# A first chunk with its order of work changed: attend's second half, a query unit, and the splitting of the value and key weights

## The chip, the cores and the metric

One core of one Trainium2 chip runs the whole program in one launch. The metric is device time in microseconds (us) from the start to the end of an execution. TensorE (PE) does the matmuls; VectorE (DVE), ScalarE (ACT) and GpSimd (POOL) do the rest, and SyncE (SP) issues nearly all transfers. Each engine works through its own list of instructions in the order written, and waits on semaphores where the list says so.

## The reference

A layer of attention followed by a routed feed-forward part, over 2048 tokens of 128 numbers, in float32. The attention has 16 heads; queries and keys of 16 numbers a head go through a feature map of second order (1, x, products of x), so that causal attention is linear: a running state of keys times values serves all earlier tokens.

```python
qf, kf = taylor_exp(q), taylor_exp(k)
A = jnp.tril(jnp.einsum('bhnf,bhmf->bhnm', qf, kf))
y = jnp.einsum('bhnm,bhme->bhne', A, v)
z = 1.0 / (jnp.einsum('bhlf,bhlf->bhl', qf, jnp.cumsum(kf, axis=2)) + EPS)
out = (y * z[..., None]).transpose(0, 2, 1, 3).reshape(b, l, N_HEADS * V_DIM) @ Wo
x = layernorm(x + out)
# feed-forward: three routers over 12 experts, top 3 each
h = gelu(sum_e C1[:, e] * (x @ W1[e].T))
x = layernorm(x + sum_e C2[:, e] * (h @ W2[e].T) + C3 @ b2)
```

## The kernel before

The tokens are cut into 16 chunks of 128. `chunk(k)`, written once for each engine, holds for chunk k the attention output (`attend`), the turning and projecting of y, the growth of the state (`grow_state`, `grow_delta`), the features and scores of chunk n = k + 1, its keys and values, and the feed-forward part of chunk c = k - 1. The order of the work on every engine is written out by hand; a step on one engine waits for others by counting semaphores. The eight PSUM banks (`s01`, `abcd` = A, B, C, DB, and `ef` = EB, FB) are handed from step to step the same way.

**Queries and keys by units.** Q and K are projected for 512 tokens at a time in four units (0 and 1 queries, 2 and 3 keys). For the first group, `project_first` makes the columns of chunk 0 alone and `project_rest` (L274) the other 384. VectorE copies unit 0 (`take_query_unit`, L876), ScalarE units 1 to 3 (`take_rest`, L656, L659), both into `qk[0]`. Units 4 to 7 are the second group; in chunk 0 unit 4 is projected right after attend (L261), its bank `bank[1]`, units 5 and 6 after the next keys, unit 7 in chunk 1. A query unit takes two copies with a parity factor (L644), a key unit one (L641). `qk_ready` counts ScalarE's copies, `qk_ready_v` VectorE's.

**Products in parts.** Where a product needs float32 accuracy at fast rate, an operand is split into a rounded part (`_hi`, one cast) and the difference to it (`_lo`), and three matmuls (L348 to L350, `in_parts`) add up the products. The weights of values and keys, `wkv`, have 1280 columns: 0 to 511 and 512 to 1023 for the two halves of the values, 1024 to 1279 for the keys. In the kernel before VectorE casts all 1280 (L1118) and makes the difference of the first 512 (L1120); GpSimd makes that of the other 768 (L1312). `values(0, 0)` waits for the first two, `values(0, 1)` and `keys(0)` for the third, and so does SP ahead of the loads of w1, x and w2 (L231 to L235), because w1 is loaded over `wkv`. `keep_steady` (L249) issues matmuls whose result nobody reads.

**Start.** On TensorE: two fillers, `project_first`, `scores(0)`, two fillers, `values(0, 0)`, `values(0, 1)`, `keys(0)`. On ScalarE: `take_first(2)`, `take_first(3)`, two `score_squares` (L679), two `take_values` (L686), `take_keys` (L770), `take_rest(1)` to `(3)`. On VectorE: unit 0 and 1 for chunk 0, the cast, the difference, two `mask_scores` (L898). On GpSimd: memsets, x in parts, the difference (L1312), `key_products(0)` (L1227).

**Chunk 0.** TensorE: `attend(0, 0)` (L397), which needs the first masked scores and the first taken values; the four rest units; `query_features(1)` (L311); `attend(0, 1)`; unit 4; `turn_y` twice (L449), which needs the first half of the query squares (L666, ScalarE) and the normalized y; the routers' product (L539), which VectorE copies into `route_w` (L1086); `grow_state(0, 0)` (L420); `query_rest(1)` (L322); `scores(1)` (L342), which waits for `rest_squares` (L673, ScalarE); `project_y` (L459); `grow_state(0, 1)`; `keys(1)`; units 5 and 6; `values(1, 0)` and `(1, 1)`; `grow_delta(0)` (L431, L436); `turn_x1(0)` (L468). Then chunk 1 begins with `route(0)` (L474), which needs x1 turned and copied by ScalarE (`take_turned_x1`, L704), and `attend(1, 0)` (L394, L397, L406).

ScalarE's list in chunk 0 is: query squares, the two taken y (L698), rest squares, unit 4, `take_state(0, 0)` (L692), score squares, `take_state(0, 1)`, keys, unit 5, `take_values(1, 0)`, unit 6, turned x1, `take_values(1, 1)`, `key_constant`. VectorE's is: rest of unit 0, `normalize(0, 0)` (L887 to L889), `key_differences` (L909, L911), `key_squares` (L920), `normalize(0, 1)`, routers, masks, `add_residual` (L938), `key_differences(1)`, `norm` (L945), `add_delta` (L925, L929), `key_squares(1)`. `norm` waits for GpSimd's `deviation` (L1232, L1233). GpSimd's is: x in parts, `first_weights` three times (L1288, L1290), `second_weights` three times (L1297, L1299), `deviation(0)`, `key_products(1)`, which waits for `grow_delta(0)`.

In chunk 1 GpSimd makes `x1_low` (L1281) and `shift_logits` (L1251) behind the key products; ScalarE's exponent (L713) waits for the latter and stands ahead of its query squares; TensorE's first-layer products `first(0, 2)` and `first(0, 0)` (L348 to L350) wait for those squares. GpSimd's `routing_mix` (L1263) writes `mix_all`, and `query_key_parts(3)` (L1211, L1213) and `deviation(1)` follow it. TensorE's `second(0, 1)` at the end of chunk 1 is the first to wait for all parts of w2.

## Time and profile before

| what | value |
|---|---|
| median of 3 runs | 368.48 us (368.35 to 369.24) |
| the profiled execution, its own time | 369.39 us |
| its span in the profile | 367.6 us |
| mean granted TensorE clock over the span | 0.992 |
| busy: TensorE, its weight loads, VectorE, ScalarE, GpSimd | 350.3, 279.2, 261.6, 254.8, 187.2 us |

Busy times are sums over the span; engines work side by side, so they don't add up. The granted clock is a share of 2.4 GHz. A matmul's end is modelled, so that neighbours overlap a little in the timeline; the chain of waits gives them back to back. The profiled execution stands 0.91 us over the median.

### The profile page before, as it was taken

How to read it: one execution, taken by the hardware profiler on the slowest of the kernel's cores; microseconds unless marked ns; L12 is line 12 of the kernel's file. 1: busy time of each engine (PE TensorE's matmuls, PEld its weight loads, DVE VectorE, ACT ScalarE, POOL GpSimd, SP SyncE). 2: the span in 40 equal slices, each digit the busy share in tenths (PEclk: the TensorE clock that was granted, in tenths of full speed). 3: DMA queues.
4: the chain of work that ended last, by engine and by line, in shares of the span. 5: the costliest groups of instructions: out<-in, count | busy, mean ns of one | idle time of the engine just before them, and what ended most of it. 6: DMA issues, size and time to landing. Idle time of an engine off the chain costs nothing.

```text
span 367.6 us, 13701 instructions
## 1 busy us (share of the span) xinstructions
PE 350.3 (95%) x5695; PEld 279.2 (76%) x5695; DVE 261.6 (71%) x680; ACT 254.8 (69%) x513; POOL 187.2 (51%) x284
## 2 busy tenths in 40 slices
PE   7888999999999999999999999999999999999892
PEld 5575878878887887888788788878778787878651
DVE  3634477767877776787777678777767868775885
ACT  3575658778786876878687687858758676876371
POOL 4797506872634647463464726346473634611133
PEclk9998999999999999999999999999999999999998
DMA  7910000000000000000000000000000000000000
GB/s 242 286 68 2 4 2 4 4 7 2 10 4 10 2 6 8 2 9 4 9 3 8 6 2 9 2 11 4 9 4 2 9 3 11 3 9 4 0 4 21
DMA packets 5534, 7.37 MB, mean 20 GB/s; under 512 B 673, under 2 KB 4321, under 8 KB 5473
## 3 DMA queue, kind: packets, MB, share of 16 engines
q1 hardware_dynamic: 5328, 6.41, 5.6%
q8 instruction: 46, 0.75, 0.8%
q14 instruction: 16, 0.12, 0.1%
q10 hardware_dynamic: 144, 0.09, 0.1%
HBM read 5.45 MB, written 1.05 MB: 18 GB/s over the span
## 4 chain that ended last, share of the span: by engine, by line
PE 84%; DVE 9%; issue 2%; POOL 1%; DMA 1%; ACT 1%; SPq 0%; POOLq 0%; DVEq 0%; ACTq 0%
PE ef L394 9%; PE ef L397 8%; PE abcd L348 8%; PE s L420 7%; PE abcd L350 7%; PE abcd L349 7%; PE ef L459 5%; PE ef L406 5%; DVE hsum L996 3%; PE ef L348 3%; DVE at L898 3%; PE abcd L436 2%; PE abcd L308 2%; PE abcd L339 2%; PE abcd L449 2%
## 5 line engine op out<-in xcount | busy, mean ns | idle before, releaser
L1227 POOL TENSOR_TENSOR kf<-k 128x1088 f32<-128x1088 f32 x30 | 66.6, 2247 | 19.0 <-PE abcd L436 16.7
L397 PE MATMUL ef<-v,at 128*64 128x66 f32 x1024 | 61.1, 224 | 0.0
L394 PE MATMUL ef<-st,qf 128*64 128x66 f32 x960 | 60.4, 227 | 0.0
L397 PEld LDWEIGHTS ef<-v,at 128*64 128x64 f32 x1024 | 51.4, 140 | 0.9 <-issue 0.8
L394 PEld LDWEIGHTS ef<-st,qf 128*64 128x64 f32 x960 | 49.5, 140 | 2.0 <-issue 0.2
L719 ACT ACT_TABLE_LOAD x32 | 41.1, 1283 | 1.7 <-PEq L1380 1.1
L898 DVE SCALAR_TENSOR_TENSOR at<-abcd,cst 128x1024 f32<-128x1024 f32 x32 | 37.6, 1216 | 4.9 <-ACT abcd L679 4.9
L679 ACT ACTIVATE abcd<-abcd,cst 128x1024 f32<-128x1024 f32 x32 | 33.5, 1085 | 10.7 <-PE abcd L339 8.4
L686 ACT ACTIVATE v<-abcd 128x512 f32<-128x512 f32 x30 | 17.8, 592 | 27.6 <-PE abcd L436 27.6
L420 PEld LDWEIGHTS s<-v,kf 128*64 128x64 f32 x840 | 28.1, 137 | 9.7 <-issue 7.8
L978 DVE TENSOR_TENSOR prod<-ef,mix_all 128x512 f32<-128x512 f32 x28 | 19.2, 687 | 21.1 <-PE ef L350 21.1
L420 PE MATMUL s<-v,kf 128*64 128x66 f32 x840 | 34.3, 227 | 0.0
L666 ACT ACTIVATE qf<-abcd,cst 128x1024 f32<-128x1024 f32 x30 | 31.8, 1110 | 2.4 <-PE abcd L311 2.4
L978 DVE TENSOR_TENSOR prod<-abcd,mix_all 128x512 f32<-128x512 f32 x33 | 22.8, 693 | 14.2 <-PE abcd L350 14.1
L459 PE MATMUL ef<-wo_sb,yT 128*128 128x128 f32 x256 | 32.8, 281 | 0.0
L459 PEld LDWEIGHTS ef<-wo_sb,yT 128*128 128x128 f32 x256 | 29.8, 191 | 2.4 <-issue 0.7
L1036 DVE TENSOR_REDUCE x_all<-prod 128x128 f32<-128x1792 f32 (+1 forms) x17 | 31.4, 1847 | 0.0
L996 DVE TENSOR_REDUCE hsum<-prod 128x128 f32<-128x1536 f32 x16 | 28.0, 1753 | 0.5
L887 DVE TENSOR_SCALAR den<-ef 128x8 f32<-128x8 f32 x32 | 5.3, 166 | 30.4 <-PE ef L406 29.1
L1232 POOL TENSOR_TENSOR ve<-mv,cst 128x1 f32<-128x1 f32 x16 | 3.0, 189 | 45.0 <-DVE mv L940 45.0
L730 ACT ACTIVATE prod<-abcd,mix_all 128x128 f32<-128x128 f32 x60 | 17.3, 379 | 10.7 <-POOL mix_all L1263 10.3
L1213 POOL TENSOR_TENSOR qk_lo<-qk,qk_hi 128x768 fp32r<-128x768 f32 x13 | 23.8, 1828 | 1.1
(214 smaller groups left out, 871.2 us busy)
## 6 DMA issues: line engine op xcount, KB each, us to landing
out<-x_all SPq DMA_DIRECT2D x16, 64.0 KB, 1.6
xT_all<-xT SPq DMA_DIRECT2D x1, 960.0 KB, 7.3
w_raw<-w1T SPq DMA_DIRECT2D x1, 768.0 KB, 4.3
w_raw<-w2T SPq DMA_DIRECT2D x1, 768.0 KB, 9.4
w_raw<-wkv SPq DMA_DIRECT2D x1, 640.0 KB, 5.1
wo_sb<-wo SPq DMA_DIRECT2D x1, 512.0 KB, 8.8
wqk_sb<-wqk SPq DMA_DIRECT2D x1, 256.0 KB, 2.9
cst<-consts SPq DMA_DIRECT2D x1, 128.0 KB, 4.0
```

Of the source, the lines that this page charges most:

```text
L348: nc.tensor.matmul(dst, xp_hi[:, 0:P], w_hi[:, cols], start=True, stop=False)
L394: nc.tensor.matmul(ef[half, p, c:c + VW], qf[k % 2][:, h, half], st[:, h, :], start=first, stop=False, skip_group_check=True)
L397: mm = nc.tensor.matmul(ef[half, p, c:c + VW], at[:, h, half], v1[:, h, :], start=first and not k, stop=True, skip_group_check=True)
L420: mm = nc.tensor.matmul(s01[half, b, c:c + VW], kf[:, h, half], v1[:, h, :], start=(k == 0 and h == HPB * b), stop=True, skip_group_check= ...
L459: mm = nc.tensor.matmul(EB[:, 0:D], yT[:, j, :], wo_sb[:, j, :], start=(j == 0), stop=(j == NH * DV // P - 1))
L666: nc.scalar.activation(qf[n % 2][:, 8 * p:8 * p + 8, :], abcd[:, 2 * p:2 * p + 2, :].rearrange("p g (j n) -> p (g j) n", j=4), ACT.Square, ...
L679: nc.scalar.activation(pair, pair, ACT.Square, bias=one_col, scale=0.25).then_inc(sq_ready, 1)
L719: nc.scalar.activation(table_out[:, loads[0]:loads[0] + 1], table_probe[:], function)
L898: nc.vector.scalar_tensor_tensor(out=at[:, heads, :], in0=abcd[:, 2 * p:2 * p + 2, :].rearrange("p g (j n) -> p (g j) n", j=4), scalar=1.0 ...
L978: return nc.vector.tensor_tensor(prod[:, 2 * u:2 * u + 2].rearrange("p a d b -> p a b d"), src[:].rearrange("p (a b d) -> p a b d", a=2, b=2),
L996: nc.vector.reduce_sum(hsum[:], prod1[:, 0:NE // 2].rearrange("p a d b -> p d a b"), AX_XY).then_inc(hsum_ready, 1)
L1227: nc.gpsimd.tensor_tensor(out4, here, ahead, ALU.mult).then_inc(kp_ready, 1)
```

## The change

On TensorE, one 512-column filler ahead of `values(0, 0)` goes. In chunk 0 `attend(0, 1)` moves from behind `query_features(1)` to ahead of it, and unit 5 moves from behind `keys(1)` to between `query_rest(1)` and `scores(1)`, into bank FB, behind a wait for `route_w`; unit 6 takes bank B.

The splitting of `wkv` is dealt out anew: VectorE casts columns 0 to 511, ScalarE 512 to 1279 (ahead of its first score squares); VectorE makes the differences of 0 to 511 and 512 to 1023, GpSimd those of 1024 to 1279. `values(0, 1)` waits for the second, `keys(0)` for the third; SP waits for both.

On ScalarE, `take_values(0, 0)` moves ahead of the second score squares; in chunk 0 `take_state(0, 0)` moves behind the score squares, unit 4 leaves the list, and unit 6 comes ahead of unit 5. On VectorE, `take_unit4` is new (two copies of unit 4, behind `route_w`), `normalize(0, 0)` comes ahead of its share of unit 0, and `key_squares(1)` comes ahead of `add_delta(0)`. On GpSimd, two of the three `second_weights` move from chunk 0 to chunk 1, behind `routing_mix`. The counts of `qk_ready` follow, since unit 4 is counted by `unit4_ready` now; three hunks that only name semaphores or renumber are left out.

```diff
@@ -228,8 +229,8 @@
                 sp.dma_start(uT_sb[:], uT).then_inc(in_routers, 16)
                 sp.dma_start(sent_sb[:], sents).then_inc(in_routers, 16)
                 sp.dma_start(b2_sb[:], b2).then_inc(in_b2, 16)
-                sp.wait_ge(wkv_ready, 2)
-                sp.wait_ge(wkv_rest_ready, 1)
+                sp.wait_ge(v_lo_ready, 1)
+                sp.wait_ge(k_lo_ready, 1)
                 sp.dma_start(w_raw[:], w1T).then_inc(in_w1, 16)
                 sp.dma_start(x_all[:], x.rearrange("(c p) d -> p c d", p=P)).then_inc(in_x, 16)
                 sp.dma_start(w2_raw[:], w2T).then_inc(in_w2, 16)
@@ -277,7 +278,9 @@
 
                     G = n // CPG
                     pe.wait_ge(qk_ready_v, 3 if n else 2)
-                    pe.wait_ge(qk_ready, 5 + 4 * G if n else 2)
+                    pe.wait_ge(qk_ready, 4 + 4 * G + (G == 0) if n else 2)
+                    if G == 1:
+                        pe.wait_ge(unit4_ready, 1)
 
                 def query_features(n):
 
@@ -522,11 +525,12 @@
                             if u % 2 == 0:
                                 pe.wait_ge(at_ready, u // 2 + 1)
                             project_rest(u, abcd[:, u])
+                        attend(0, 1)
                     query_features(n)
                     if k:
                         grow_state(k, 0, range(0, 4))
-                    attend(k, 1)
-                    if k == 0:
+                        attend(k, 1)
+                    else:
                         project_unit(4, bank[1])
                     if k:
                         pe.wait_ge(qf_ready, 2 * n)
@@ -545,10 +549,13 @@
                     query_rest(n)
                     if k:
                         first(c, 1)
+                    else:
+                        pe.wait_ge(rw_ready, 1)
+                        project_unit(5, FB)
                     scores(n)
                     project_y(k)
                     if k == 0:
-                        pe.wait_ge(qk_ready, 6)
+                        pe.wait_ge(unit4_ready, 1)
                     grow_state(k, 1)
                     if k:
                         pe.wait_ge(prod1_v, 2 * c + 2)
@@ -556,12 +563,12 @@
                     if n < LAST:
                         keys(n)
                     for U in range(4, 4 * NGRP):
-                        if unit_chunk(U) == k and U != 4:
+                        if unit_chunk(U) == k and U not in (4, 5):
                             pe.wait_ge(at_ready, 2 * n + 1)
-                            project_unit(U, FB if U == 6 else B)
+                            project_unit(U, B)
                     values(n, 0)
                     values(n, 1)
-                    pe.wait_ge(qk_ready, min(k + 8, 4 * NGRP + 1) if k else 7)
+                    pe.wait_ge(qk_ready, min(k + 7, 4 * NGRP) if k else 6)
                     grow_delta(k)
                     if k:
                         bias2(c)
@@ -578,11 +585,11 @@
                 for u in range(4):
                     project_first(u, abcd[:, u])
                 scores(0)
-                keep_steady(FB, 512)
                 keep_steady(FB, 256)
                 values(0, 0)
-                pe.wait_ge(wkv_rest_ready, 1)
+                pe.wait_ge(v_lo_ready, 1)
                 values(0, 1)
+                pe.wait_ge(k_lo_ready, 1)
                 keys(0)
                 for k in range(LAST):
                     chunk(k)
@@ -792,11 +799,12 @@
                     take_turned_y(k, 0)
                     take_turned_y(k, 1)
                     rest_squares(n)
-                    if k == 0:
-                        take_unit(4, bank[1])
-                    take_state(k, 0)
+                    if k:
+                        take_state(k, 0)
                     score_squares(n, 0)
                     score_squares(n, 1)
+                    if k == 0:
+                        take_state(0, 0)
                     if k:
                         gelu(c)
                     if c >= 1:
@@ -807,11 +815,11 @@
                     if n < LAST:
                         take_keys(n)
                     for U in range(4, 4 * NGRP):
-                        if unit_chunk(U) == k and U not in (4, 6):
+                        if unit_chunk(U) == k and U not in (4, 5):
                             take_unit(U, B)
+                    if k == 0:
+                        take_unit(5, FB)
                     take_values(n, 0)
-                    if k == 0:
-                        take_unit(6, FB)
                     take_turned_x1(k)
                     take_values(n, 1)
                     if k:
@@ -823,11 +831,13 @@
                 load_table(ACT.Exp)
                 take_first(2)
                 take_first(3)
+                act.wait_ge(in_kv, 16)
+                nc.scalar.activation(wkv_hi[:, 512:], wkv_sb[:, 512:], ACT.Copy).then_inc(hi_rest_ready, 1)
                 act.wait_ge(in_cst, 16)
                 score_squares(0, 0)
-                score_squares(0, 1)
                 act.wait_ge(init_g, N_INIT_G)
                 take_values(0, 0)
+                score_squares(0, 1)
                 take_values(0, 1)
                 take_keys(0)
                 take_rest(1)
@@ -876,6 +886,13 @@
                         last = nc.vector.tensor_scalar(qk[0][:, 2 * u + e, cols], abcd[:, u, cols], parity[e], None, ALU.mult)
                     last.then_inc(qk_ready_v, 1)
 
+                def take_unit4():
+
+                    dve.wait_ge(unit_done, 9)
+                    for e in range(2):
+                        last = nc.vector.tensor_scalar(qk[1][:, e, :], bank[1], parity[e], None, ALU.mult)
+                    last.then_inc(unit4_ready, 1)
+
                 def normalize(k, d):
 
                     ob = ef[:, :, 0:4 * DE].rearrange("p b (h e) -> p b h e", e=DE)
@@ -1065,10 +1082,9 @@
                     if k:
                         take_routes(c)
                         find_tops(c)
+                    normalize(k, 0)
                     if k == 0:
                         take_query_unit(0, 5, slice(P, GRP))
-                    normalize(k, 0)
-                    if k == 0:
                         key_differences(0)
                         key_squares(0)
                     if k:
@@ -1084,6 +1100,7 @@
                                               sent_sb[:].unsqueeze(1).broadcast_to([P, NCH, NR, ZW - NE])).then_inc(init_v, 1)
                         dve.wait_ge(rw_done, 1)
                         nc.vector.tensor_copy(route_w[:], FB[:, 0:NR * NE]).then_inc(rw_ready, 1)
+                        take_unit4()
                     if k:
                         first_mult(c, 0)
                     if c >= 1:
@@ -1100,8 +1117,10 @@
                     if n < LAST:
                         key_differences(n)
                     norm(k)
+                    if k == 0:
+                        key_squares(n)
                     add_delta(k)
-                    if n < LAST:
+                    if k and n < LAST:
                         key_squares(n)
                     if k:
                         add_bias2(c)
@@ -1115,9 +1134,11 @@
                 take_query_unit(0, 1, slice(0, P))
                 take_query_unit(1, 2, slice(0, P))
                 dve.wait_ge(in_kv, 16)
-                nc.vector.tensor_copy(wkv_hi[:], wkv_sb).then_inc(wkv_ready, 1)
+                nc.vector.tensor_copy(wkv_hi[:, 0:512], wkv_sb[:, 0:512]).then_inc(wkv_ready, 1)
                 dve.wait_ge(wkv_ready, 1)
                 nc.vector.tensor_tensor(wkv_lo[:, 0:512], wkv_sb[:, 0:512], wkv_hi[:, 0:512], ALU.subtract).then_inc(wkv_ready, 1)
+                dve.wait_ge(hi_rest_ready, 1)
+                nc.vector.tensor_tensor(wkv_lo[:, 512:1024], wkv_sb[:, 512:1024], wkv_hi[:, 512:1024], ALU.subtract).then_inc(v_lo_ready, 1)
                 mask_scores(0, 0)
                 mask_scores(0, 1)
                 dve.wait_ge(init_g, N_INIT_G)
@@ -1205,7 +1226,9 @@
                         nc.gpsimd.tensor_copy(form_r[:], form[:, 0:P]).then_inc(form_ready, 1)
                         pool.wait_ge(qk_ready_v, 3)
                     if n == IN_PARTS or n % CPG == 0:
-                        pool.wait_ge(qk_ready, 5 + 4 * (n // CPG))
+                        pool.wait_ge(qk_ready, 4 + 4 * (n // CPG) + (n // CPG == 0))
+                    if n == CPG:
+                        pool.wait_ge(unit4_ready, 1)
                     if n > IN_PARTS:
                         pool.wait_ge(s_done, n)
                     nc.gpsimd.tensor_copy(part_hi[:], qk[b][:, :, cols]).then_inc(parts_ready, 1)
@@ -1308,8 +1331,8 @@
                 take_x(0)
                 nc.gpsimd.memset(st[:], 0.0).then_inc(init_g, 1)
                 nc.gpsimd.memset(sx[:], 0.0).then_inc(init_g, 1)
-                pool.wait_ge(wkv_ready, 1)
-                nc.gpsimd.tensor_tensor(wkv_lo[:, 512:], wkv_sb[:, 512:], wkv_hi[:, 512:], ALU.subtract).then_inc(wkv_rest_ready, 1)
+                pool.wait_ge(hi_rest_ready, 1)
+                nc.gpsimd.tensor_tensor(wkv_lo[:, 1024:], wkv_sb[:, 1024:], wkv_hi[:, 1024:], ALU.subtract).then_inc(k_lo_ready, 1)
                 pool.wait_ge(init_g, N_INIT_G)
                 key_products(0)
                 pool.wait_ge(in_xT, 16)
@@ -1319,13 +1342,16 @@
                     if k == 0:
                         for u in ORDER:
                             first_weights(u)
-                        for u in ORDER2[0]:
+                        for u in ORDER2[0][:1]:
                             second_weights(u)
                     if k:
                         x1_low(c)
                         shift_logits(c)
                         routing_picks(c)
                         routing_mix(c)
+                    if k == 1:
+                        for u in ORDER2[0][1:]:
+                            second_weights(u)
                     if k % CPG == 2 and k // CPG + 2 in range(G_PARTS, NGRP):
                         take_unit_x(k // CPG + 2)
                     if k == 2:
```

## Rows read from the trace of the kernel before

**Rows 1.** The page, part 1: busy us (share of the span) x instructions

```profile
...
PE 350.3 (95%) x5695; PEld 279.2 (76%) x5695; DVE 261.6 (71%) x680; ACT 254.8 (69%) x513; POOL 187.2 (51%) x284
...
```

**Rows 2.** Waits of TensorE, 50 us to the end: waiting <- releaser: us, times, longest

```profile
...
PE abcd L348 <- DVE at L898: 2.0, 5, 0.7
...
```

**Rows 3.** Chain of waits, 0 to 48 us: start us, us, what

```profile
...
11.84 1.09 PE ef L397 x32
...
15.70 0.66 issue
...
17.50 1.09 PE ef L397 x32
...
22.44 0.70 ACT qx L673
...
27.82 0.86 PE abcd L261 x2
...
31.32 0.64 PE abcd L436 x32
...
33.61 0.29 ACT x1T L704
...
35.00 0.22 PE ef L397 x4
...
38.58 1.07 PE abcd L311 x8
...
40.39 0.12 PE ef L397 x4
...
47.11 0.91 PE abcd L342 x9
...
```

**Rows 4.** Windows: stretch, us, busy by engine, granted clock, DMA share, GB/s

```profile
...
31.90:34.00 2.10, 0.38 (x5) 0.20 (x2) 1.41 (x4) 1.44 (x4) 1.90 (x1) 0.99 0.00 0
34.00:37.40 3.40, 3.40 (x54) 3.33 (x56) 0.52 (x4) 1.00 (x4) 3.32 (x5) 0.50 0.02 5
...
```

**Rows 5.** Timeline of VectorE: start us, us, line, op, tiles, [idle before <- releaser]

```profile
...
7.23 0.83 DVE L1118 CAST wkv_hi<-w_raw 128x1280 fp32r<-128x1280 f32 x1 [1.14 <-DMA w_raw<-wkv]
8.09 0.69 DVE L1120 TENSOR_TENSOR wkv_lo<-w_raw,wkv_hi 128x512 fp32r<-128x512 f32 x1
9.07 2.36 DVE L898 SCALAR_TENSOR_TENSOR at<-abcd,cst 128x1024 f32<-128x1024 f32 x2 [0.29 <-ACT abcd L679]
...
32.99 0.41 DVE L920 TENSOR_TENSOR kf<-kdiag,abcd 128x256 f32<-128x256 f32 x1
...
```

**Rows 6.** Timeline of TensorE, 7.6 to 12 us

```profile
...
10.53 0.50 PE L348 MATMUL s<-wkv_hi,x_hi 128*128 128x512 f32 x1 [0.60 <-POOL wkv_lo L1312]
...
```

**Rows 7.** Timeline of ScalarE, 0 to 50 us

```profile
...
7.88 2.09 ACT L679 ACTIVATE abcd<-abcd,cst 128x1024 f32<-128x1024 f32 x2 [1.43 <-PE abcd L342]
...
12.02 0.59 ACT L770 ACTIVATE k<-s 128x512 f32<-128x512 f32 x1
14.45 1.05 ACT L659 ACTIVATE qk<-abcd,cst 128x384 f32<-128x384 f32 x2 [1.84 <-PE abcd L274]
...
37.93 0.23 ACT L713 ACTIVATE ex<-ex 128x36 f32<-128x36 f32 x1 [2.93 <-POOL ex L1251]
39.72 2.12 ACT L666 ACTIVATE qf<-abcd,cst 128x1024 f32<-128x1024 f32 x2 [1.55 <-PE abcd L311]
...
```

**Rows 8.** Timeline of GpSimd, 0 to 50 us

```profile
...
8.14 2.34 POOL L1312 TENSOR_TENSOR wkv_lo<-w_raw,wkv_hi 128x768 fp32r<-128x768 f32 x1 [1.87 <-DVE wkv_hi L1118]
...
24.33 1.27 POOL L1299 TENSOR_TENSOR w_lo<-w_raw,w_hi 128x512 fp32r<-128x512 f32 x1
...
32.10 4.41 POOL L1227 TENSOR_TENSOR kf<-k 128x1088 f32<-128x1088 f32 x2 [1.90 <-PE abcd L436]
...
37.65 0.25 POOL L1251 TENSOR_TENSOR ex<-z_all,top_all 128x36 f32<-128x36 f32 x1
...
```

**Rows 9.** DMA issues of the page, part 6: KB each, us to landing

```profile
...
xT_all<-xT SPq DMA_DIRECT2D x1, 960.0 KB, 7.3
...
```

More of the change, by code:

```diff
@@ L187, in block_kernel @@
         pool_step, table_ready = sem("pool_step"), sem("table_ready")
-        steady_ready, wkv_rest_ready = sem("steady_ready"), sem("wkv_rest_ready")
+        steady_ready, unit4_ready = sem("steady_ready"), sem("unit4_ready")
+        hi_rest_ready, v_lo_ready, k_lo_ready = sem("wkv_hi_rest_ready"), sem("wv_lo_ready"), sem("wk_lo_ready")
         last_y_ready, half_sum = sem("last_y_ready"), sem("half_sum_ready")
@@ L372, in attend @@
                         if k == 1:
-                            pe.wait_ge(qk_ready, 8)
+                            pe.wait_ge(qk_ready, 7)
                         if k:
@@ L466, in turn_x1 @@
                     if k == 0:
-                        pe.wait_ge(qk_ready, 8)
+                        pe.wait_ge(qk_ready, 7)
                     nc.tensor.transpose(X1_TURNED[k], x1_all[:, k], ident).then_inc(x1t_done, 1)
```

## The prediction

> **What bounds the kernel now.** I read the page first: TensorE is busy for 350.3 of 367.6 us [rows 1]. Then the waits of TensorE from 50 us on: the largest is 2.0 us in all, in five pieces [rows 2]. So from the second chunk on the engine that sets the end is never short of work, and whatever the first chunk gains is handed on whole, if nothing there moves. The change edits only the start and chunk 0 (and one block of GpSimd work in chunk 1), so the sum is made on the chain of waits of the first 47 us [rows 3]. The reader is to see there where TensorE waits: 0.66 us at 15.70 (for ScalarE's copies of units 1 to 3, which end at about 16.3), from 22.42 to 23.18 for the squares of the rest features, and from 31.96 to the turn of x1 (ready 33.61). Then the clock, by windows: in 31.9 to 34.0 TensorE was busy for 0.38 of 2.10 us, and in the next 3.40 us it was granted 0.50, the 1.2 GHz level, with all of them busy [rows 4]. Four matmuls of attend take 0.22 us at 35.00 and 0.12 at 40.39 [rows 3]: half of the 3.40 us, 1.7, is the price of that dip. Last the engines' timelines of the start [rows 5 to 8] and one DMA [rows 9].
>
> **The start, to attend(0,0).** VectorE's cast shrinks from 1280 columns (0.83 us) to 512: by columns 0.33, with a fixed part perhaps 0.45; I take 0.43, so it ends at 7.66 and the first difference (0.69) at 8.38 instead of 8.78 [rows 5]. TensorE drops one 512-column filler and is free at about 8.1; values(0,0) begins at 8.43. It now begins on the difference, at 8.88, and is over 0.60 ahead of 10.53 [rows 6], so it takes 1.05: done at 9.5. ScalarE gets a 768-column cast that the trace does not show there: a 512-column copy takes 0.59 [rows 7], so 0.6 to 0.9; I take 0.79. It runs 7.25 to 8.04 and puts score squares (now at 7.88, 1.05 each) at 8.08 to 9.13. VectorE's new second difference (0.69, same shape) runs 8.41 to 9.10, GpSimd's 256 columns by its 1.27 us per 512 [rows 8] take some 0.7, to 8.8. Mask(0,0) then runs 9.17 to 10.37 (2.36 for two [rows 5]), take_values(0,0) 9.52 to 10.1, the other score squares 10.1 to 11.15, mask(0,1) to 12.4. TensorE has values(0,1) at 9.31 to 10.0 and keys(0) to 10.35. So attend(0,0) starts at 10.43, on the mask, where the chain has 11.84: **1.4 earlier**. ScalarE takes values(0,1) and the keys by 12.15 instead of 12.61, and GpSimd's key products start 0.5 earlier. The load of xT is issued at 2.6 and takes 7.3 [rows 9]: it lies ready at 10, 1.5 before the rest units need it.
>
> **Rest units, attend(0,1), features.** attend(0,0) takes 1.09, the four units 2.77 (12.93 to 15.70): they end at 14.30. Now attend(0,1) stands there. It needs normalize(0,0) and mask(0,1): VectorE ends the mask at 12.4 and the normalizing at 13.5, since that now precedes its share of unit 0. attend(0,1) runs 14.30 to 15.39 and covers ScalarE's copies of units 1 to 3, which end 1.8 us after they start (13.0 to 14.85), and VectorE's of unit 0 (1.1, by ScalarE's 1.05 for the same shape [rows 7], to 14.65). The 0.66 wait has gone. Features follow to 16.53. In the old chain both were done at 18.59: **2.06 earlier**.
>
> **To the scores.** Unit 4, the turns of y, the routers' product, the growth and the rest features take 3.83 now (18.59 to 22.42). Query squares begin at 16.6 and the turn needs their first half (1.06 [rows 7]), to 17.7, a stall of 0.1 behind unit 4. So rest features end at 20.46. Their squares take 0.70 on ScalarE; unit 5 (0.86, as at 27.82 [rows 3]) now lies beside them and costs nothing here. It needs the copy of route_w, done by 19.2. scores(1) begin at 21.4 instead of 23.18. take_unit4, two copies of some 0.7, lands in a hole of VectorE and ends by 20.7, before anything asks for it.
>
> **To the end of chunk 0.** From the scores to the end of grow_delta the chain takes 8.78 (23.18 to 31.96); unit 5's 0.86 has left it: 29.32. ScalarE lost unit 4's copy ahead of the score squares (they start with the scores' end, 22.55), takes unit 6 by 27.7 and unit 5 by 29.0, and both waits in front of grow_delta and of the turn are met. x1 is ready at about 28.4 (VectorE's masks end at 26.1, then residual, key differences, GpSimd's deviation), so the old wait of 1.3 us in front of the turn is gone. What is late next is take_values(1,0), which waits for grow_delta: 29.36 to 29.96, then x1T (0.29), so route(0) starts at 30.26, not 33.94: **3.7 earlier**, 0.6 of TensorE idle in place of 1.7. Key squares(1), 0.41 at 32.99 [rows 5], now precede add_delta; left behind its 1.1 us they would be done at 31.0 and hold route by 0.7.
>
> **Chunk 1, where part is lost again.** Route, attend(1,0) and its rest took 4.64 (33.94 to 38.58). With so little idle time before them I take the clock to stay at 2.4 GHz: 4.64 - 1.7 = 2.94, features at 33.20, attend(1,1) over at 37.4, which is **5.4 earlier**. But GpSimd starts its 4.41 us of key products only on grow_delta's end, and from there to the end of shift_logits lie 5.94 (31.96 to 37.90 [rows 8]): 35.26. ScalarE has the exponent (0.23) ahead of the query squares (2.12) [rows 7]: 37.66, and first(0,2) waits for these, a stall of 0.3. The table load, the first products and the taken y follow on ScalarE, to 40.9; TensorE wants the y at 40.66: 0.3 more. Rest features start at 40.95 and scores(2) at 42.31 instead of 47.11. **The sum is 4.8.** The two second-weight parts that moved into chunk 1 cost GpSimd 2 x 1.9 us after mix_all (36.8), to 40.7. Behind them wait the parts of chunk 3's query (3 us, to 43.7; needed near 55) and deviation(1) (needed near 48), and second(0,1) wants the weights near 50. SP issues the w1, x and w2 loads 1 us sooner; what they feed is waited for by nobody now, at 17.4 and later. Were that slack gone, the wait would stand in front of second(0,1), us for us; it is some 4 us (deviation) to 9 us (weights).
>
> The profiled execution took 369.39 (span 367.6), 0.9 over the median of 368.48. 369.39 - 4.8 = 364.6; against the median **363.7**. Measurement tells 0.3%, 1.1 us, from no change.
>
> **Rivals.** (A) **The clock dips all the same**, in another stretch or this one. For it: the old fall came after 2.1 us with 0.38 busy, and 0.6 us idle remain. Against: at 22.4 a wait of 0.7 in busy surroundings did not bring it. Price: features at 34.9, attend(1,1) over at 39.1; ScalarE's 0.6 of stalls then lie hidden, so it costs 1.1: 364.8. Chance 0.17.
>
> (B) **The two differences get in each other's way.** GpSimd's 768 columns took 2.34 us, beginning 0.05 after VectorE's 0.69 us difference; by the 1.27 for 512 it should be 1.9 [rows 5, 8]. The one that started later was about 0.4 long, VectorE's was not. In the new order GpSimd starts (8.08) ahead of VectorE's second difference (8.41). If that one now is the later and waits 0.7, mask(0,0) moves from 9.17 to 9.85 and attend(0,0) with it: gain 4.1, 364.4. For no wait: the casts and differences of GpSimd stand beside VectorE work all along. Chance 0.15. The Trainium skill (SBUF — State Buffer, Who interferes with whom) states that a VectorE instruction with two SBUF inputs and a GpSimd one that reads SBUF exclude each other for a whole instruction, whichever issues first; by that rule the time would be this rival's, or, if VectorE keeps the turn, the forecast's. The old trace agrees in that only the second one was long.
>
> (C) **A reordered wait holds more than I see**, most likely unit 5 in front of the scores or score squares(0,1) behind take_values(0,0) (features then wait for the copies as they do now). Each is worth about 1.2: 1.4 to 2.4 lost, 366. Chance 0.07.
>
> (D) **Slower.** The missing filler lets the clock fall at the start. TensorE would idle around 8.2 and run at 1.2 GHz from about 10. Each us so costs a half; beyond 9.6 us of it, up to the rest features at 20.5, the 4.8 are eaten. Lasting to 24 us it gives 7 lost: 370.7. For: the filler is what fills that hole now. Against: the hole shrinks with it (0.3 us), and the present 0.60 us ahead of 10.53 [rows 6] let no clock fall. Chance 0.03.
>
> (E) **Nothing arrives**: TensorE's later chunks are bound by something that its busy time hides, and the time stays 368.5. Against it the 2.0 us of waits. Chance 0.03.
>
> **Numbers.** The forecast has 0.55, with its own range 362.9 to 364.4 (the two casts' bounds 0.2, the clock's stretch 0.3, small overlaps 0.3). The range 362.6 to 366.2 takes in A, B and most of C. Faster: 0.55 + 0.17 + 0.15 + 0.07 = 0.94; same 0.03; slower 0.03.
>
> **What would show it.** attend(0,0) at 10.4, no wait ahead of the features, scores(1) near 21.4, grow_delta's end near 29.3, route at 30.3, granted clock 1.00 from 30 to 38, a stall of 0.3 in front of the first-layer products and scores(2) near 42.3, then nothing but a shift. Wrong: any clock of 0.50 in the first 45 us (A, D), a second difference that ends after 9.3 (B), a wait ahead of scores(1) or the features (C), or a gain at 47 us that is gone at 340.

## The result, and the profile after

The changed kernel took 366.03 us (median of 5 runs, 365.56 to 367.76), the kernel before beside it 369.1 us (5 runs). The ratio is 0.9934, 95% interval 0.9913 to 0.9955: by it 2.4 us were gained (1.7 to 3.2) where 4.8 were forecast; the two medians lie 3.1 apart. Timed twice more against the kernel before on other chips it gave 0.9920 (0.9896 to 0.9943) and 0.9931 (0.9911 to 0.9951). Its first profiled execution took 367.76 us, the slowest of the five. Its chain of waits in order of time (start us, us, what), to be held beside [rows 3]:

```profile
...
2.09 6.09 DMA w_raw<-wkv
...
8.21 0.44 DVE wkv_hi L1137
...
8.66 0.69 DVE wkv_lo L1139
9.36 1.15 DVE wkv_lo L1141
...
12.34 1.96 PE ef L400 x32
14.30 2.93 PE abcd L275 x8
17.23 1.09 PE ef L400 x32
18.32 1.07 PE abcd L314 x8
...
24.53 1.08 PE abcd L345 x16
...
31.75 0.64 PE abcd L439 x32
...
32.52 4.41 POOL kf L1250 x2
...
38.36 0.23 ACT ex L720
38.59 2.02 ACT qf L673 x2
...
45.12 1.15 PE abcd L345 x16
...
```

What was forecast of the order is there: attend(0,1) ahead of the features and no wait in front of them, no wait ahead of the turn of x1 and a short one (0.68) ahead of route, GpSimd's key products and ScalarE's squares in front of the first-layer products of chunk 1. But attend(0,0) begins at 12.34, not at 10.43, and takes 1.96 us. Two things are seen at once. The second difference, L1141, takes 1.15 us in the chain where the first took 0.69, and the windows of the same kernel (as in [rows 4]) show the clock:

```profile
7.90:11.00 3.10, 1.41 (x5) 0.89 (x6) 2.76 (x4) 2.34 (x4) 0.82 (x1) 1.00 1.05 352
11.20:14.60 3.40, 3.40 (x38) 2.96 (x37) 1.82 (x3) 1.85 (x3) 1.40 (x1) 0.50 0.87 293
...
31.00:38.00 7.00, 6.32 (x146) 4.68 (x145) 3.65 (x18) 2.60 (x8) 5.40 (x5) 1.00 0.02 4
```

TensorE was busy for 1.41 us of the 3.10 before 11 us and then, from about 11.2 to 14.6 us, was granted 0.50, the 1.2 GHz level. There is no fall in the old place, at 34 us: 1.00 from 31 to 38 us.

A third profile of the same kernel (`f1_after_third`, 365.76 us) has no fall. Its chain:

```profile
...
2.08 5.51 DMA w_raw<-wkv
...
7.62 0.44 DVE wkv_hi L1137
...
8.77 1.15 DVE wkv_lo L1141
...
11.29 1.09 PE ef L400 x32
...
22.46 1.08 PE abcd L345 x16
...
29.67 0.64 PE abcd L439 x32
...
38.58 0.50 PE abcd L351
...
43.04 1.15 PE abcd L345 x16
...
```

From attend(0,0) to scores(2) lie 31.75 us (11.29 to 43.04); the prediction had 31.88 (10.43 to 42.31). In this part it erred by 0.1, and by no more than 0.15 in any third of it: 19.02 against 18.89 to grow_delta's end, then 8.27 against 8.38 to first(0,2), then 4.46 against 4.61.

For all profiles, the starts of three groups in the engines' timelines and what lies between them (my subtraction). "Cast" is VectorE's, which begins as soon as the load of `wkv` has landed. A timeline has a start up to 0.1 us earlier than the chain of waits, as 11.22 for 11.29. The short names are those of the experiments below; `before`, b1, q3, b2 and f3 have the old order of work, p1 and q1 the old start and the rest of the change.

```
                  cast  attend(0,0)  scores(2)  own time | cast to  attend to  scores(2)
                                                         | attend   scores(2)  to the end
before            7.23    11.77       47.11     369.39   |  4.54     35.34     322.28
before, 2nd (b1)  7.47    13.09       46.88     369.17   |  5.62     33.79     322.29
q3                7.47    12.03       45.81     368.24   |  4.56     33.78     322.43
b2                7.56    13.04       46.99     369.29   |  5.48     33.95     322.30
f3                7.94    12.47       46.42     368.70   |  4.53     33.95     322.28
changed           8.21    12.27       45.12     367.76   |  4.06     32.85     322.64
changed, 2nd (e0) 7.75    11.92       43.73     366.23   |  4.17     31.81     322.50
changed, 3rd (f1) 7.62    11.22       43.04     365.76   |  3.60     31.82     322.72
e1                8.28    11.87       43.69     366.17   |  3.59     31.82     322.48
e2                8.10    11.36       43.17     365.87   |  3.26     31.81     322.70
f2                7.56    10.83       42.66     365.60   |  3.27     31.83     322.94
e3                7.54    10.98       42.81     365.41   |  3.44     31.83     322.60
p1                6.96    11.51       43.33     365.65   |  4.55     31.82     322.32
q1                6.96    11.49       43.32     365.71   |  4.53     31.83     322.39
p2                7.56    11.16       43.30     365.78   |  3.60     32.14     322.48
p3                7.58    11.19       43.81     366.34   |  3.61     32.62     322.53
p4                7.16    10.76       44.60     367.18   |  3.60     33.84     322.58
```

### The profile page after: what moved, and what is told of

Its sections match the earlier page's. It is cut to its first block, busy times and chain, and to the rows that moved or that the text cites. A ratio compares the mean times of both kernels' runs of the same rounds, so it can differ in the third digit from the quotient of the medians.

```text
span 366.0 us, 13701 instructions
## 1 busy us (share of the span) xinstructions
PE 349.7 (96%) x5693; PEld 277.5 (76%) x5693; DVE 264.3 (72%) x683; ACT 253.8 (69%) x512; POOL 185.9 (51%) x284
## 4 chain that ended last, share of the span: by engine, by line
PE 82%; DVE 9%; POOL 2%; issue 2%; DMA 2%; ACT 1%; SPq 0%; POOLq 0%; DVEq 0%
PE ef L397 8%; PE abcd L351 8%; PE ef L400 8%; PE s L423 7%; PE abcd L353 7%; PE abcd L352 7%; PE ef L462 5%; PE ef L409 5%; DVE hsum L1013 3%; PE ef L351 3%; DVE at L915 3%; PE abcd L439 2%; PE abcd L311 2%; PE abcd L342 2%; PE abcd L452 2%
## 5 line engine op out<-in xcount | busy, mean ns | idle before, releaser
L397 PE MATMUL ef<-st,qf 128*64 128x66 f32 x960 | 59.1, 225 | 0.0
L397 PEld LDWEIGHTS ef<-st,qf 128*64 128x64 f32 x960 | 48.5, 137 | 1.9 <-issue 0.2
L995 DVE TENSOR_TENSOR prod<-abcd,mix_all 128x512 f32<-128x512 f32 x33 | 22.8, 692 | 14.8 <-PE abcd L353 14.6
L673 ACT ACTIVATE qf<-abcd,cst 128x1024 f32<-128x1024 f32 x30 | 31.8, 1110 | 1.5 <-PE abcd L314 1.5
```

The source lines that it names most:

```text
L397: nc.tensor.matmul(ef[half, p, c:c + VW], qf[k % 2][:, h, half], st[:, h, :], start=first, stop=False, skip_group_check=True)
L673: nc.scalar.activation(qf[n % 2][:, 8 * p:8 * p + 8, :], abcd[:, 2 * p:2 * p + 2, :].rearrange("p g (j n) -> p (g j) n", j=4), ACT.Square, ...
L995: return nc.vector.tensor_tensor(prod[:, 2 * u:2 * u + 2].rearrange("p a d b -> p a b d"), src[:].rearrange("p (a b d) -> p a b d", a=2, b=2),
```

## The experiments

Every edit stands against the changed kernel unless the kernel before is named. Ratios are to the kernel before on the same chip, with 95% intervals.

**The changed kernel again** (`e0_after_again`).

> The changed kernel once more, for a second profile. My theory (the shortfall is made at the start: a late weight load, VectorE's second difference held by GpSimd, and a fall of the clock once the filler is gone): where the load lands near 7.2 us and the clock stays up, scores(2) begin between 42.5 and 43.5 us instead of 45.12, and the second difference again takes over 1.0 us. Rival (the start is sound and the first profile was a rare bad one): the second difference takes 0.7 us and scores(2) begin near 42.3. Time: 365.5 to 366.3 by both.

365.62 us, 0.9920 (0.9896 to 0.9943), beside 368.38 for the kernel before. The clock column shows no fall, yet scores(0) took 2.09 us where the first profile of the kernel before has 1.16, and the filler behind them 1.22: TensorE was slow from the start to about 10 us. That made attend(0,0) late, at 11.92. scores(2) at 43.73, a little past the 43.5 expected. The second difference took 1.21 us again, so its length is no accident of one execution.

**The filler back** (`e1_filler_back`).

> The changed kernel with the 512-column filler back. If the missing filler lets the clock fall in many of the runs, this is 0.5 to 1.5 us faster than the changed kernel in the median and its spread is smaller. If the clock falls by itself, from the wait for the weights, no difference (0.2 us). If the filler stands in the way of values(0,0), up to 0.4 us slower.

```diff
                 scores(0)
+                keep_steady(FB, 512)
                 keep_steady(FB, 256)
```

366.17 us, 0.9937 (0.9913 to 0.9961). Neither gain nor the expected narrowing: four of seven executions at 365.5 to 366.2 and three at 367.1 to 367.3, at mean granted clocks that don't tell the groups apart (0.993 to 0.997, and 0.995 to 0.996). In the changed kernel the filler earns nothing, and it may cost: of the 21 executions of the three runs that have the new order and this filler (this one, `e3_both`, `p1_old_start`) nine took 366.9 to 367.5 us, of the 41 of the changed kernel, `e2`, `f2`, `p2` and `q1` without it two took 366.9 or more. A slow start of TensorE, in which a filler takes twice its time (see `b1_before_again`), would do this; no profile caught one of the nine.

**GpSimd behind VectorE** (`e2_pool_after_vector`, and again as `f2_pool_after_vector_again`).

> The changed kernel, GpSimd's 256-column difference also waits for VectorE's second difference, so that they no longer lie beside each other. My theory: VectorE's second difference takes 0.69 instead of 1.22 us, values(0,1), keys(0) and the first mask come 0.4 to 0.5 earlier and the time falls by 0.3 to 0.5 us. Rival (the length of the second difference has another cause, such as what ScalarE or the transfers do): it stays at 1.2 us and nothing is gained; keys(0) then wait 0.3 to 0.8 longer and the time rises by as much.

> The changed kernel with GpSimd's difference behind VectorE's second. By the profiles attend(0,0) comes 3.25 us behind the cast in place of 3.6: 0.3 us faster than the changed kernel in the median. Rival (the spread in the landing of the weights hides it): within 0.2 either way.

```diff
                 pool.wait_ge(hi_rest_ready, 1)
+                pool.wait_ge(v_lo_ready, 1)
                 nc.gpsimd.tensor_tensor(wkv_lo[:, 1024:], ...
```

365.57 us, 0.9914 (0.9886 to 0.9943), and 365.48 us, 0.9910 (0.9888 to 0.9933); the changed kernel beside them gave 365.62 and 366.26. Timeline of VectorE, then of GpSimd, in `f1_after_third` (start us, us, line, operation):

```profile
...
8.08 0.69 DVE L1139 TENSOR_TENSOR wkv_lo<-w_raw,wkv_hi 128x512 fp32r<-128x512 f32 x1
8.69 1.22 DVE L1141 TENSOR_TENSOR wkv_lo<-w_raw,wkv_hi 128x512 fp32r<-128x512 f32 x1
9.83 1.21 DVE L915 SCALAR_TENSOR_TENSOR at<-abcd,cst 128x1024 f32<-128x1024 f32 x1
...
```

```profile
...
8.54 0.82 POOL L1335 TENSOR_TENSOR wkv_lo<-w_raw,wkv_hi 128x256 fp32r<-128x256 f32 x1 [2.08 <-ACT wkv_hi L835]
...
```

and the same lines of `f2_pool_after_vector_again`:

```profile
...
8.02 0.69 DVE L1139 TENSOR_TENSOR wkv_lo<-w_raw,wkv_hi 128x512 fp32r<-128x512 f32 x1
8.63 0.68 DVE L1141 TENSOR_TENSOR wkv_lo<-w_raw,wkv_hi 128x512 fp32r<-128x512 f32 x1
...
```

```profile
...
9.47 0.75 POOL L1336 TENSOR_TENSOR wkv_lo<-w_raw,wkv_hi 128x256 fp32r<-128x256 f32 x1 [2.98 <-DVE wkv_lo L1141]
```

With GpSimd begun 0.15 ahead, VectorE's instruction is 0.54 longer; moved apart, it takes 0.68. From the cast to attend(0,0) there are 3.27 us instead of 3.60, in both profiles. That GpSimd's difference lengthens VectorE's is shown: only GpSimd's was moved. The medians differ by 0.8 us on one chip and by 0.05 on the other, with intervals that overlap, so 0.3 is the price by the traces and the timing only leans that way. The Trainium skill (SBUF — State Buffer, Who interferes with whom) states that issue order decides which of the two is held; old and new trace together agree, as the one that began later was long both times: VectorE's here, and GpSimd's 2.34 us in [rows 8], which is long only by its columns, since no run has it alone. The hold is not of the whole overlap, though: VectorE's ends at 9.91, 0.55 us after GpSimd's, and alone it takes 0.68.

**Both** (`e3_both`).

> Both edits: the filler back and GpSimd behind VectorE. By my theory their gains add: 0.8 to 2 us faster than the changed kernel, 364 to 365.2. By the rivals (clock by itself, difference long for another reason) 366 or a little more.

365.58 us, 0.9931 (0.9906 to 0.9957). The expected 364 to 365.2 is missed: there is no sum of gains. Five executions lie at 365.1 to 365.7, three at 367.2 to 367.5. The fillers now end later than the first difference, so attend(0,0) is 3.44 behind the cast, not 3.26.

**The kernel before again** (`b1_before_again`).

> The kernel before, unchanged, for a second profile. My theory: the fall of the clock behind the wait for x1 (1.7 us) and the early landing of the weights (7.2 us) are not in every execution. Then without the fall scores(2) begin between 45.4 and 46.5 us instead of 47.11 (the earlier, if the weights land by 7.3), and the time is 367.5 to 368.4. Rival: the fall is there every time, scores(2) at 47 or later and 368.4 or more.

368.18 us, 0.9991 (0.9966 to 1.0016). The fall at 34 us is not there (granted clock 1.00 from 31 to 40 us), and attend to scores(2) takes 33.79 instead of 35.34. The waits in that place were the same as in the first profile, and TensorE was as little busy there (0.38 us of the 2.10 from 33.25 to 35.35):

```profile
...
34.62 0.30 PE L468 MATMUL ef<-cst,x_all 128*128 128x128 f32 x1 [1.36 <-ACT qk L641]
35.28 0.41 PE L474 MATMUL abcd<-route_w,x1T 128*128 128x36 f32 x2 [0.37 <-ACT x1T L704]
...
```

```profile
...
31.00:40.00 9.00, 7.28 (x150) 5.38 (x150) 3.83 (x18) 3.48 (x10) 6.29 (x7) 1.00 0.01 2
```

So these waits alone do not decide whether the clock falls. scores(2) still begin at 46.88, because the start was slow. Timeline of TensorE:

```profile
6.68 2.09 PE L342 MATMUL abcd<-qk 32*128 32x256 f32 x16 [0.46 <-ACT qk L650]
8.71 2.70 PE L249 MATMUL ef<-prod 128*128 128x512 f32 x4
11.05 0.58 PE L348 MATMUL ef<-wkv_hi,x_hi 128*128 128x512 f32 x1
...
```

The fillers run to 11.05, and values(0,0) wait behind them for 2 us with their operands ready at 9.0. The expected 45.4 to 46.5 left this second disturbance out. How often the fall occurs can be estimated from the mean granted clocks on record: 3.4 us at half speed take 1.7 of some 367 us, 0.005 of the mean, and the first profile has 0.992. Of the 79 timed executions of the kernel before in this run and beside the others, 14 have 0.992 or less, all of them at 369.1 us or more; the median of the 79 is 368.85. So a fall somewhere is in about one execution of six, not in the median.

**The wait filled, in the kernel before** (`b2_gap_filled`).

> The kernel before, with seven small matmuls in the wait between grow_delta(0) and the turn of x1 (their result is in columns that nobody reads). They keep TensorE busy where it waited 1.3 us. If the fall behind that wait costs 1.7 us in most executions, the time falls by 1 to 1.7; if it is in few of them, by 0 to 0.5; the granted clock from 32 to 38 us is 1.00 in both. If the matmuls outlast the wait, up to 0.3 slower.

```diff
                     if k:
                         bias2(c)
+                    else:
+                        pe.wait_ge(st_ready, 2)
+                        for i in range(7):
+                            nc.tensor.matmul(bank[1][:, 456:512], steady[:, 0:P], steady[:, 0:56], start=False, stop=True,
+                                             skip_group_check=True)
                     turn_x1(k)
```

369.13 us, 1.0001 (0.9984 to 1.0017): nothing gained. Eight of 12 executions lay at 368.9 to 369.4, four at 367.6 to 368.1, none higher; of the 23 executions of the kernel before beside it five lay above that, up to 370.34, at clocks of 0.989 to 0.993. Its profile has the slow start too. None of the 12 has a mean clock of 0.992 or less, which fits that the fall of the old order sits at this wait, but 12 are few. The fall explains at most part of the slow executions.

**The long filler out of the kernel before** (`q3_before_no_filler`), and **that with the wait filled** (`f3_gap_filled_no_filler`).

> The kernel before with the 512-column filler ahead of values(0,0) left out, and nothing else. My theory now: in the executions in which TensorE begins slow (scores(0) take 2.09 us instead of 1.15) the fillers run to 11.0 us and hold values(0,0) for 1.6 us; without the long one these executions gain 1 to 1.7 us and the others nothing: the median falls by 0.5 to 1.2 us. Rival (the filler keeps the clock up): the clock falls between 10 and 15 us in half the executions and the time rises by 0.5 to 1.5.

> The kernel before with small matmuls in the wait ahead of the turn of x1 and without the long filler ahead of values(0,0). If that wait is where the clock falls, the group of executions at 369.5 to 370.6 that the kernel before shows without the filler is gone and nearly all lie at 367.6 to 368.4. Rival (the clock falls elsewhere, at the start): the group stays, with a granted clock of 0.989 to 0.992.

```diff
                 scores(0)
-                keep_steady(FB, 512)
                 keep_steady(FB, 256)
```

369.59 us, 1.0001 (0.9981 to 1.0022), and 368.63 us, 1.0004 (0.9984 to 1.0025). The first refutes me: seven of 12 executions at 369.5 to 370.6, all with a mean granted clock of 0.992 or less, five at 367.6 to 368.4, all at 0.993 or more. Beside them the kernel before had three of 17 at 0.992 or less. So in the old order the filler seems to guard the clock, and by the ratio it is worth what it costs; that this cost is the slow start is argued, not shown. With the wait filled as well, eight of 12 are at 367.8 to 368.9, but four stay at 370.1 to 370.5, three of them at 0.992 or less: with that wait gone, the clock can fall only in another place, which no profile caught. The undisturbed profile of `q3_before_no_filler` is the fair partner of the changed kernel's third: attend to scores(2) 33.78 us. Its chain:

```profile
...
8.38 2.35 POOL wkv_lo L1311
...
12.10 1.09 PE ef L397 x32
...
15.96 0.66 issue
...
23.45 1.15 PE abcd L342 x16
...
31.59 0.64 PE abcd L436 x32
...
34.21 0.41 PE abcd L474 x2
...
45.81 1.15 PE abcd L342 x16
...
```

**The old start** (`p1_old_start`), and **without its filler** (`q1_old_start_no_filler`). Casts and differences as before (VectorE 1280 and 512 columns, GpSimd 768), ScalarE's old order.

> The changed kernel with the start of the kernel before (casts, differences, filler, order of ScalarE), and the rest of the change kept. By the prediction's sum the start gives 1.4 us at attend(0,0), so 1.4 slower than the changed kernel. By my theory now (the start gives only what is left after VectorE's second difference is held, and the ready fillers run slower) 0.3 to 0.9 slower. Rival (the new start gives nothing): the same or faster by 0.3.

> The changed kernel with the old casts, differences and order of ScalarE at the start, but without the 512-column filler, as the change has it. If the new dealing out of the weights gives nothing, this is as fast as the changed kernel or up to 0.4 us faster, 365.2 to 365.8, without the group of executions near 367 that the old start with the filler has. If the new dealing out is worth something, 0.3 to 1 us slower.

```diff
-                nc.vector.tensor_copy(wkv_hi[:, 0:512], wkv_sb[:, 0:512]).then_inc(wkv_ready, 1)
+                nc.vector.tensor_copy(wkv_hi[:], wkv_sb).then_inc(wkv_ready, 1)
...
-                nc.scalar.activation(wkv_hi[:, 512:], wkv_sb[:, 512:], ACT.Copy).then_inc(hi_rest_ready, 1)
```

366.36 us, 0.9934 (0.9909 to 0.9958), and 366.34 us, 0.9926 (0.9903 to 0.9949). By the profiles the new start is worth 0.95 us (4.55 and 4.53 from the cast to attend against 3.60). The times can neither confirm nor refute this: the changed kernel was not timed on these two chips, and its ratios elsewhere (0.9920 to 0.9934) lie on both sides of 0.9926. These two profiles also had the earliest casts, 6.96.

**attend(0,1) behind the features** (`p2_attend_behind`).

> The changed kernel with attend(0,1) behind the features again. TensorE then waits for the copies of units 1 to 3 ahead of the features: 0.6 to 1.2 us at 15 to 16 us, and the time rises by that. Rival (the wait comes back in another place, as chunk 1 is bound by GpSimd's products and ScalarE): under 0.3.

```diff
                             project_rest(u, abcd[:, u])
-                        attend(0, 1)
                     query_features(n)
                     if k:
                         grow_state(k, 0, range(0, 4))
-                        attend(k, 1)
-                    else:
+                    attend(k, 1)
+                    if k == 0:
                         project_unit(4, bank[1])
```

365.63 us, 0.9916 (0.9894 to 0.9938): no slower than the changed kernel on other chips (0.9920 to 0.9934), so the expected 0.6 to 1.2 is missed and the rival holds. The wait ahead of the features is back, in TensorE's timeline:

```profile
...
15.75 1.14 PE L314 MATMUL abcd<-qk,cst 32*128 32x512 f32 x8 [0.66 <-issue]
...
```

but attend to scores(2) grows only by 0.32 (32.14), since the squares then start earlier and the stall ahead of the turn of y goes. By the profiles the move is worth 0.3, not the 0.66 that it removes.

**Unit 5 behind keys(1)** (`p3_unit5_behind`).

> The changed kernel with unit 5 back behind keys(1). By the prediction TensorE waits 0.7 to 0.9 us ahead of scores(1), and the 0.86 us of the unit stand behind keys(1) again: grow_delta's end 0.8 later, the time 0.8 to 0.9 slower. Rival (unit 5's copies on ScalarE decide, or chunk 1 takes it back): under 0.3.

366.87 us, 0.9942 (0.9919 to 0.9965). scores(1) wait for the squares again:

```profile
...
22.30 1.15 PE L345 MATMUL abcd<-qk 32*128 32x256 f32 x16 [0.93 <-ACT qx L677]
...
```

and attend to scores(2) takes 32.62, 0.80 more. The unit's move holds as forecast. Together with the 0.32 of attend(0,1) it makes up what chunk 0 gained: from attend(0,0) to grow_delta (L436, L439) the chain has 19.49 us in `q3_before_no_filler` and 18.38 in `f1_after_third`, 1.11 less; another 0.85 is gained from there to scores(2).

**Key squares behind add_delta** (`p4_squares_behind`).

> The changed kernel with key_squares(1) behind add_delta(0) again. By the prediction route(0) waits for the squares: 0.7 us later. But GpSimd's key products, which set first(0,2), start at grow_delta's end whatever TensorE does, so my theory now is that TensorE only comes up to 0.7 later at first(0,2), where the chain of GpSimd and ScalarE had ended as late as itself: 0.4 to 0.7 us slower. Rival: nothing.

```diff
-                    if k == 0:
-                        key_squares(n)
                     add_delta(k)
-                    if k and n < LAST:
+                    if n < LAST:
                         key_squares(n)
```

366.39 us, 0.9932 (0.9907 to 0.9957). TensorE's timeline, and the windows:

```profile
...
29.74 0.33 PE L471 MATMUL ef<-cst,x_all 128*128 128x128 f32 x1
31.44 0.38 PE L477 MATMUL abcd<-route_w,x1T 128*128 128x36 f32 x2 [1.37 <-DVE kf L937]
...
```

```profile
...
32.00:35.00 3.00, 3.00 (x59) 3.00 (x59) 0.37 (x4) 0.00 (x0) 2.92 (x4) 0.50 0.03 8
...
```

Route waits 1.37 us, for the squares, where in the changed kernel it waits 0.68, for x1T; behind this longer wait the clock fell to 0.50. The profile lost 2.0 between attend and scores(2), fall and all. The median is 0.1 to 0.8 above those of the changed kernel on other chips; two of the six executions, at 367.2 and 367.5, have a mean clock of 0.992. What the swap is worth without the fall isn't shown, but the wait is 0.7 shorter by it.

**The changed kernel, third time** (`f1_after_third`).

> The changed kernel, to be timed on one chip with the next. attend(0,0) 3.6 us behind the cast in an undisturbed profile and 31.8 us from there to scores(2); 365.4 to 366.2.

366.26 us, 0.9931 (0.9911 to 0.9951), on the chip of `f2_pool_after_vector_again`; a little past the 366.2 expected, with 3.60 and 31.82 in the profile as expected. The moves of unit 4 to VectorE and of the second weights to chunk 1 were not taken back by themselves, so their shares are open.

## Why the prediction was half right

**The sign and the order of the chain: right.** Rest units, attend(0,1) and features without a wait, unit 5 beside the rest squares, grow_delta to first(0,2) by way of GpSimd (8.27 us in the third profile, 38.58 less 30.31; forecast 8.38), second weights out of everybody's way: all stand in the trace. The working from attend(0,0) to scores(2) came out at 31.88 and was 31.8 in eight profiles.

**The step that failed most is "I take the clock to stay at 2.4 GHz: 4.64 - 1.7".** In that stretch the clock did stay up. The error is in what it was taken from: the fall of [rows 4] was in the one profiled execution, and not in the median that the forecast is held against (some 14 of 79 executions show such a fall in their mean clock). In the kernel before without it, attend to scores(2) is 33.78 and 33.79, so 1.55 of the forecast 4.8 was the removal of a disturbance that two of three profiles of the old order (the kernel before again, and with the filler out) don't have. "369.39 - 4.8 = 364.6; against the median 363.7" kept the 0.91 between that execution and the median as a constant, though it was itself a sign that the execution had something extra. Undisturbed against undisturbed, the part behind attend(0,0) gives 33.78 - 31.82 = 2.0, not 3.4. That 366.03 still lies within "362.6 to 366.2" is luck: this end of the range was there for rival C, a wait ahead of scores(1) or the features, and no profile of the changed kernel has one; the forecast's own range ended at 364.4.

**The start, "1.4 earlier", was mis-sized: 0.95.** Counted from the cast, 4.54 became 3.60 where the forecast had 3.20. Of the missing 0.4, 0.33 is VectorE's second difference held by GpSimd, as the two runs that move them apart show. That is rival B, whose mechanism and order of issue were right and whose chance of 0.15 was too low; it put the hold at 0.7. Its path was another: not the mask but values(0,1) and keys(0) in TensorE's own list. In the first profile the cast was also at 8.21 instead of 7.23. Over all 17 profiles it stood between 6.96 and 8.28 with a load that nothing ahead of it changes; a start at 7.23 was an early one, and no experiment here moved it on purpose.

**Rival D**, a fall at the start, was seen in the first profile (0.50 from 11.2 to 14.6 us) at a price of 1.5 us, not 4.8: 1.03 behind attend(0,0) (32.85 against 31.82) and 0.46 ahead of it (4.06 against 3.60), where keys(0) already ran slow. It is in few executions: one of the 17 timed ones of the changed kernel lay above 367. That the missing filler was its cause is not shown; TensorE there waited 1.67 us for the late first difference, while `e2_pool_after_vector`, without the filler too, waited 0.84 at a cast of 8.10 and had no fall.

**The balance.** 0.95 + 2.0 = 2.9, less 0.1 to 0.6 that the profiles with the new start take longer from scores(2) to the end (322.5 to 322.9 against 322.3 to 322.4), leaves 2.3 to 2.8; measured 2.4 to 3.0 by the ratios. The medians of the kernel before hold slow starts too, and these cost it more than the changed kernel (5.62 - 4.56 = 1.06 in `b1_before_again`, 4.17 - 3.60 = 0.57 in `e0_after_again`). Of the last stretch, 0.2 to 0.3 is lost in one place: between the turns of h (`ef<-cst,hh`) at about 197 and 219 us lie 21.62 to 21.68 us in all ten profiles with the new start and 21.38 to 21.41 in all seven with the old one. Why stays open. So does where the clock falls in the executions of `f3_gap_filled_no_filler` near 370.

## What to carry to other kernels

Before a disturbance seen in one profiled execution (a fall of the clock, an early load) is counted as a gain, take a second and third profile of the same kernel, and ask whether the median has it: an execution that lies above the median may be showing what the others lack. Make the sum between undisturbed stretches, and put the disturbance beside it with a chance of its own. When two subtractions are split between VectorE and GpSimd, look at which will start first; the one on the path should be ahead or alone.

## What was not expected of the hardware

In four profiles (`b1_before_again`, `b2_gap_filled`, `e0_after_again`, `f3_gap_filled_no_filler`) scores(0) took 2.09 us instead of 1.15, while the granted clock of those windows reads 1.00. The matmuls' own durations show the lower speed, the column does not, so a column of 1.00 at a kernel's start is to be checked against them. A filler there costs double: 2.3 us to 11.05 in `b1_before_again` against 1.2 to 8.88 before. The clock fell behind three different stretches with waits in them (0.38 us busy of 2.10, 1.41 of 3.10, and a wait of 1.37 in `p4_squares_behind`), and did not fall behind the 0.7 us wait of the changed kernel's route in any of its profiles. But it did not fall either in `b1_before_again` and `q3_before_no_filler`, which have the first of these stretches again, with the same waits of 1.36 and 0.37 us and 0.38 and 0.39 us busy of 2.10. The same list of instructions can bring a fall in one execution and none in the next. The version with GpSimd behind VectorE's second difference is the fastest by its ratios, 0.9914 and 0.9910; the changed kernel beside it was slower by 0.8 us on one chip and by 0.05 on the other.
